# First experts' weights in two full-width halves, and later packs requested one after another

### Which function is being tuned?

```python
# 32 images of 3x96x96, 16x16 patches: 36 tokens of 192 features each
h = tok(x)                                        # patch embedding
h = h + attn0(layernorm(h))                       # 12 heads of 16, position tables
h = h + experts(layernorm(h))
h = h + attn1(layernorm(h))                       # rotary, causal, with sinks
h = h + ffn1(layernorm(h))                        # ternary weights, quantised rows

def experts(xf):                                  # S=8 groups, M=64 experts each, R=16, H=32
    z = einsum('nd,sdr->nsr', xf, P)
    topv, topi = top_k(einsum('nsr,smr->nsm', z, C), 4)
    w = softmax(topv)
    h = gelu(einsum('nsr,nskrh->nskh', z, W1[s, topi]) + b1[s, topi])
    yl = einsum('nskh,nskhr->nskr', h, W2[s, topi]) + b2[s, topi]
    comb = einsum('nskr,nsk->nsr', yl, w)
    return gelu(comb @ G1 + g1b) @ G2 + g2b
```

### What was edited?

The weights of the first experts' product are laid out with zeros in the 15 unused rows of each quadrant, so that each half is one transfer over 128 partitions with a semaphore of its own. SyncE waits for the landing of `sums0` before it issues `choice`, and so on through half 0 of `w1`, `w2`, `experts`, half 1 of `w1`, `ffn` and `attention1`. TensorE waits for each half at its first fill.

```diff
-        loaded_w1 = sem("loaded_w1")
+        loaded_w1 = [sem(f"loaded_w1_half{h}") for h in range(HALVES)]
+
+        def load_w1(eng, h):
+            eng.dma_start(w1[:, h, :], ins["w1"][h]).then_inc(loaded_w1[h], 16)
...
-                for pack in PACKS:
-                    if pack not in ("experts", "w2", "ffn", "attention1"):
-                        load(sp, pack)
-
-
-                for j in range(HH):
-                    sp.dma_start(w1[QUAD * j:QUAD * j + R_, :, :], ins["w1_rows"][j]).then_inc(loaded_w1, 16)
-                sp.dma_start(w1[R_:128:QUAD, :, :], ins["w1_bias"]).then_inc(loaded_w1, 16)
+                load(sp, "first")
+                load(sp, "qkv0")
+                load(sp, "keys0")
+                load(sp, "sums0")
+                await_pack(sp, "sums0")
+                load(sp, "choice")
+                await_pack(sp, "choice")
+                load_w1(sp, 0)
+                sp.wait_ge(loaded_w1[0], 16)
                 load(sp, "w2")
+                await_pack(sp, "w2")
                 load(sp, "experts")
+                await_pack(sp, "experts")
+                load_w1(sp, 1)
+                sp.wait_ge(loaded_w1[1], 16)
                 load(sp, "ffn")
+                await_pack(sp, "ffn")
                 load(sp, "attention1")
...
                     h, k = divmod(f, FILLS)
+                    if k == 0:
+                        pe.wait_ge(loaded_w1[h], 16)
                     for c, j in places(k):
...
-                pe.wait_ge(loaded_w1, 16 * (HH + 1))
                 fill(0)
...
-    out["w1_rows"] = by_units(a["L0_ffn_W1"].reshape(HALVES, HH, M_, R_, H_).transpose(0, 1, 3, 2, 4))
-    out["w1_bias"] = by_units(a["L0_ffn_b1"].reshape(HALVES, HH, 1, M_, H_)).reshape(HH, HALVES, CH * 128)
+    w1 = z(HH, QUAD, HALVES, CH * 128)
+    w1[:, :R_] = by_units(a["L0_ffn_W1"].reshape(HALVES, HH, M_, R_, H_).transpose(0, 1, 3, 2, 4))
+    w1[:, R_:ROWS1] = by_units(a["L0_ffn_b1"].reshape(HALVES, HH, 1, M_, H_))
+    out["w1"] = w1.transpose(2, 0, 1, 3).reshape(HALVES, 128, CH * 128)
```

### What did one profiled run look like?

How to read it: one execution, slowest core, us unless ns; L and a number is a source line. 1 busy time by engine, 2 the same in 40 slices (tenths; PEclk the granted TensorE clock), 3 DMA queues, 4 the chain that set the end, 5 groups by cost and what they waited for, 6 DMA issues and landing times.

```text
span 129.6 us, 3371 instructions; the slowest of 8 cores (124.8 to 129.6 us)
## 1 busy us (share of the span) xinstructions
PE 105.0 (81%) x1455; PEld 71.3 (55%) x1469; DVE 68.9 (53%) x176; ACT 56.7 (44%) x106; POOL 33.4 (26%) x52
## 2 busy tenths in 40 slices
PE   6978899318818999998899979997889857899941
PEld 1563897205607965565677756565496545544420
DVE  5007015403601016278999578883723777694991
ACT  4004205105201061279787399954506342756810
POOL 8303980000000000049000000000299999100300
PEclk9999999955896557999999999999999999999998
DMA  4999998999960000000000000000000000000001
GB/s 81 207 299 301 235 128 101 124 373 424 280 228 14 0 0 0 0 8 0 0 5 0 5 8 0 5 0 0 0 8 0 5 0 0 5 0 3 0 0 34
DMA packets 2335, 9.32 MB, mean 72 GB/s; under 512 B 572, under 2 KB 1100, under 8 KB 1868
## 3 DMA queue, kind: packets, MB, share of 16 engines
q1 hardware_dynamic: 2320, 9.11, 28.0%
HBM read 9.00 MB, written 0.11 MB: 70 GB/s over the span
## 4 chain that ended last, share of the span: by engine, by line
PE 57%; DVE 16%; issue 10%; ACT 9%; DMA 5%; SPq 1%; DVEq 0%
PE banks L567 8%; PE banks L729 8%; PE banks L658 7%; PE banks L777 5%; PE banks L689 5%; DMA x_and_tok_w<-in_emb_dram 5%; ACT hidden L957 3%; PE banks L225 3%; PE banks L641 2%; PE banks L840 2%; PE banks L741 2%; PE banks L241 2%; PE banks L214 2%; PE banks L624 1%; DVE ln_xn L113 1%
## 5 line engine op out<-in xcount | busy, mean ns | idle before, releaser
L567 PE MATMUL banks<-zeros 128*128 128x512 bf16 x112 | 30.8, 401 | 3.4 <-issue 1.8
L1107 DVE TENSOR_TENSOR hidden<-hidden,weights_by_expert 128x864 f32<-128x864 f32 (+1 forms) x22 | 21.4, 1023 | 3.8 <-ACT hidden L957 3.7
L957 ACT ACTIVATE hidden<-banks 128x864 f32<-128x864 f32 (+1 forms) x22 | 18.0, 866 | 4.3 <-PE banks L729 4.0
L567 PEld LDWEIGHTS banks<-zeros 128*128 128x128 bf16 x126 | 11.6, 103 | 13.1 <-issue 1.7
L1319 POOL TENSOR_SCALAR pack_ffn_f<-pack_ffn_f,w_inverse 128x192 f32<-128x192 f32 (+1 forms) x6 | 4.2, 722 | 31.6 <-DVE ln_xn L113 31.6
L729 PE MATMUL banks<-z_by_head,w_by_row 17*128 17x144 f32 x256 | 11.2, 300 | 1.4 <-ACT hidden L957 1.4
L576 ACT ACT_TABLE_LOAD x9 | 11.5, 1283 | 0.9 <-PEq L1513 0.7
L1301 POOL TENSOR_TENSOR expert_exp<-expert_scores,best 128x320 f32<-128x320 f32 x2 | 1.5, 730 | 37.8 <-ACT expert_scores L937 37.7
L729 PEld LDWEIGHTS banks<-z_by_head,w_by_row 17*128 17x128 f32 x256 | 8.7, 184 | 4.6 <-ACT hidden L957 3.8
L777 PE MATMUL banks<-hidden,pack_w_f 128*16 128x144 f32 x256 | 9.9, 288 | 0.0
L777 PEld LDWEIGHTS banks<-hidden,pack_w_f 128*16 128x16 f32 x256 | 6.3, 96 | 2.7 <-issue 1.3
(11 more groups left out here) (177 smaller groups left out, 172.7 us busy)
## 6 DMA issues: line engine op xcount, KB each, us to landing
pack_ffn_f<-in_pack_ffn_f_dram SPq DMA_DIRECT2D x1, 1760.0 KB, 26.1
pack_attention_f<-in_pack_attention_f_dram SPq DMA_DIRECT2D x1, 1452.5 KB, 27.4
w_by_row<-in_w_rows_dram SPq DMA_DIRECT2D x4, 256.0 KB
pack_w_f<-in_pack_w_f_dram SPq DMA_DIRECT2D x1, 1024.0 KB, 21.3
pack_qkv_f<-in_pack_qkv_f_dram SPq DMA_DIRECT2D x1, 594.0 KB, 8.3
pack_sums_f<-in_pack_sums_f_dram SPq DMA_DIRECT2D x1, 592.0 KB, 10.5
pack_choice_f<-in_pack_choice_f_dram SPq DMA_DIRECT2D x1, 512.0 KB, 10.5
x_and_tok_w<-in_emb_dram SPq DMA_DIRECT2D x1, 504.0 KB, 6.1
```

The lines of the kernel that those rows point to most:

```text
L567: nc.tensor.matmul(ps[:, bank, :], zeros[:, 0:128], zeros[:, :], start=True, stop=True)
L957: nc.scalar.activation(hidden[:, at:at + width].rearrange("p (b n) -> p b n", b=banks), ps[:, bank:bank + banks, 0:run], ACT.Gelu_apprx_ta ...
L1107: nc.vector.tensor_tensor(own, own, weights, ALU.mult).then_inc(mult_done, 1)
```

### What were the times without the change?

| what | value |
| --- | --- |
| time, median of 3 runs | 130.95 us (130.55, 130.95, 132.2) |
| span of the profiled execution, slowest core | 129.6 us (its own time is not listed apart from the three above) |
| spans of the eight cores | 124.8 to 129.6 us, mean clock 0.931 to 0.966 |
| TensorE busy | 105.0 us (81%) |
| VectorE, ScalarE, GpSimd busy | 68.9, 56.7, 33.4 us |
| moved by transfers | 9.32 MB in 2335 packets |
| instruction queues | 11 packets, 0.18 MB and 4 packets, 0.03 MB |
| chain that ended last | PE 57%, DVE 16%, issue 10%, ACT 9%, DMA 5% |

### Did it help?

The kernel now needs 8.3% less time.

The changed kernel takes 120.22 us (median of 4 runs, 119.79 at the lowest) against 130.75 us for the kernel before beside it. The ratio is 0.917, with a 95% interval of 0.910 to 0.924. The ratios here rest on undisturbed runs alone, so a median of all runs can lie above what its ratio gives.

What follows compares the result with a forecast made beforehand. TensorE was taken to bound the stretch, twice waiting for its own instructions. Minus 3.6 and 2.5 us for the waits and 3.4 for the clock made 9.5: 130.95 to 121.5 us, range 117.5 to 127.5.

Steps and rivals of the forecast that it cites:

- Both pauses are waits for TensorE's own code: Loops of small matmuls: TensorE's waits of 5.09 us from 23.70 and 3.02 from 36.01 are for instructions fetched behind bulk data.
- The clock falls after each pause: After the two waits the clock drops to 0.70, then 0.56, slowing class products and output projection; at most 4.4 us returns.
- the estimate was 2.0: Output projection: its 3.92 us would be about 2.0 at full clock.
- 3.4 had been counted: Clock's return after the waits: 3.4 us counted of at most 4.4, since the clock may dip again.
- The first wait shrinks to about 1.5 us and the second to 0.5: TensorE's two instruction waits, 5.09 and 3.02 us: minus 3.6 for the first, minus 2.5 for the second.
- a block still queues behind at most one pack: Transfer queue: with one transfer kept outstanding, an instruction fetch waits behind no more than one pack.
- The loads end near 45 us instead of 39: Transfers: at about 350 GB/s plus a pause per pack, loads end near 45 us, before experts' and later weights are read.
- The padding: Transfers: the change adds some 0.9 MB of padding but replaces the slow shape.
- The way to a slower end, a third wait as the train of loads grows longer: After 39 us: both waits stay, a third of 3 us joins, giving 134 us; slower by over 2% had chance 0.07.

### Why was the prediction right, and what in it was off?

The main cause of the gain is shown. TensorE's code comes in blocks over the same transfer engines as the weights. In the kernel before, two blocks came late, and TensorE stood still for 5.09 us and 3.02 us, with its clock lowered after each. In the changed kernel both waits are gone (0.15 us is left of the first), the clock stays at 1.00 through that stretch, and the kernel takes 120.22 us where it took 130.75, a ratio of 0.917. SyncE's waits between the packs are enough for it: with these alone, and the old narrow transfers kept, the ratio was 0.914.

Point by point:

- *Both pauses are waits for TensorE's own code.* Right. With 24 matmuls added far ahead of them, the first pause moved from 12 to 36 matmuls ahead of the end of its loop on the six cores that still had it, and the second from 3 to 27 on the two that did. A wait for data that a matmul needs would have stayed at the same matmul.
- *The clock falls after each pause.* Right, and this is about a third of the gain. The class products went from 5.67 to 3.44 us and the output projection from 3.92 to 2.19 (the estimate was 2.0), 3.96 us in all; 3.4 had been counted. With the new layout but none of SyncE's waits, a core that paused for 1.19 us lost 1.97 us more in the class products and 0.52 in the projection than a core without a pause.
- *The first wait shrinks to about 1.5 us and the second to 0.5.* Here a term was mis-sized: 0.15 us and nothing were left, and the waits gave 8.0 us, not 6.1. The reasoning was that a block still queues behind at most one pack. On the slowest core that fits, as its two packets of code moved when the pack in flight had at most 0.01 MB left. But TensorE has some 4.0 us and 6.9 us of work from one crossing to the next, and the packets came 1.5 to 2.0 and 4.0 to 4.5 us into it, early enough.
- *Against this,* the last of the embedding's transfers landed later on the slowest core: its last ten products began at 9.05 us where they began at 7.78. Nothing in the change touches this transfer, and the start varies between the cores whose timelines show it, from 7.64 to 8.35 us before and from 7.94 to 9.05 after. It is minus 1.27 us in this comparison of two cores and isn't put down to the change.
- The sum from the two traces: 7.96 of waits (8.11 less 0.15), 3.96 of the two products at full clock, 0.90 left over (0.5 of it between the two crossings, where the clock was 0.70), minus 1.27, which is the 11.55 us by which the experts' part starts earlier. The forecast had 6.1 + 3.4 = 9.5, and 121.5 us.
- *The loads end near 45 us instead of 39.* Low: they end at 52.6 us, as each pack pays its own time to land (6.0 to 7.7 us for those of 1 to 1.8 MB) before the next is issued. It costs nothing: GpSimd waits for the last one until 53.30 us, off the path, and TensorE first reads it at 82.73 us. The padding came out as foreseen: 0.99 MB more.
- *The way to a slower end, a third wait as the train of loads grows longer,* didn't come: past 32 us no pause for code is longer than 0.16 us.

What the prediction didn't separate is the parts of the change. The new layout without SyncE's waits gave 0.962, by mending the first wait and leaving the second on some cores. The longest waits in the profiled executions, by what was in the queue: with the narrow transfers in flight and nothing queued behind them, 0.44 us. With a deep queue of wide packs it was 2.31 us. With both, it was 5.09 us; with the narrow ones put last, 8.07 us, but only in the stretch in which they ran; with everything issued at once after a single pause, 8.66 us, and the kernel was slower than before by 1.9%. So a crossing that meets narrow transfers in a full queue is the bad case, and the change avoids both halves of it. SyncE's waits are the part that gives the whole ratio by itself; in two of its four executions one or two cores were late, and no trace of those was kept.

It stays open why the second wait of the kernel before was 3.02 us, when by the rates its narrow transfers had passed (115 GB/s up to 23.70 us, 347 GB/s from 28.79): with the new layout issued at once, the same crossing cost at most 2.31 us, and five of the eight cores showed none. Whether the narrow transfers left the transfer engines with unequal backlogs was not tried.

### What carries over to other kernels?

A pause of a tight loop of small matmuls that the profile puts down to nothing, at the same instruction on every core, is likely to be a block of code on its way: look up the packets of the instruction queue around it. Weights that are needed late should then be requested as late, and one after another, since a full queue delays the code of an engine that has no other wait. Add to the price of each such pause what TensorE loses afterwards at the lower clock, here twice the pause where that was 1.19 us, and about half of the two long ones together.

### What did the runs show of the hardware?

- In the kernel before, a packet of code of 16 KB moved 7.2 to 7.7 us after TensorE had gone on from one crossing with a full queue of transfers, and 2.0 to 2.5 us after it had gone on from the next with nothing in flight; TensorE went on 2.3 to 3.0 us after the start of a packet that it was waiting for. Where TensorE doesn't stop, the packet can move ahead of the crossing.
- With each pack waited for before the next, twelve of sixteen packets of code moved beside at most 0.01 MB of data in the half microsecond, in the gaps between packs.
- Four transfers over 16 partitions each, together with a fifth of the bias rows, moved 1088 KB in 11.8 us; halves of 1024 KB over 128 partitions landed in 6.0 us each.
- The Trainium skill, "DMA: Bandwidth & Descriptors", section "Queues, rings and completion order", says that each transfer engine takes turns between the queues that have work, a packet at a time. With a short queue the traces agree, as code passed between narrow transfers that took 11.8 us in all. By turns alone the full queue should not matter much, and the 7.2 to 7.7 us of the kernel before, with 347 GB/s of wide packs moving, say that it does.
- A clock of 0.50 (1.2 GHz) followed a pause of 1.19 us, and lasted for at least 4 us; ahead of the pause it was 1.00.
